# Feed-forward quantization: the rounding unit as a rising square made by ScalarE

**Profiler page.** The page is one execution under the profiler, slowest core; times in us unless marked ns, Lnnn a source line. Parts: engine busy times, 40 slices in busy tenths (PEclk is TensorE's granted clock), DMA queues, the critical chain, the costliest instruction groups (busy, mean ns, idle before and its releaser), DMA issues. The chain is left out here.

```text
span 1859.9 us, 55190 instructions; the slowest of 8 cores (1850.6 to 1859.9 us)
## 1 busy us (share of the span) xinstructions
PE 1652.2 (89%) x24102; PEld 1218.4 (66%) x24102; DVE 1504.7 (81%) x2433; ACT 950.6 (51%) x1465; POOL 395.4 (21%) x349
## 2 busy tenths in 40 slices
PE   6999999999999999678888889997785999999977
PEld 4787878887778887578878766776672334333333
DVE  6888888888887777599999858888677799999827
ACT  4444444444444444366556456554461677777751
POOL 1000000000000000189988724352200000000000
PEclk9999999999999999799999999998895999999988
DMA  5000000000000000300000000000045143333000
GB/s 150 3 3 15 15 14 14 15 13 14 14 11 3 3 4 3 98 1 1 1 1 1 1 21 1 1 1 1 34 168 87 38 62 61 59 56 58 2 2 11
DMA packets 33182, 49.26 MB, mean 26 GB/s; under 512 B 6808, under 2 KB 24864, under 8 KB 31392
## 3 DMA queue, kind: packets, MB, share of 16 engines
q1 hardware_dynamic: 32656, 44.85, 10.7%
q10 hardware_dynamic: 288, 0.89, 0.2%
HBM read 33.13 MB, written 12.32 MB: 24 GB/s over the span
## 5 line engine op out<-in xcount | busy, mean ns | idle before, releaser
L2049 DVE TENSOR_REDUCE soft_pm<-soft_ring 128x1 f32<-128x1024 f32 x256 | 310.4, 1223 | 41.9 <-PE soft_ring L2103 39.1
L2038 ACT ACTIVATE soft_pk<-soft_ring 128x1024 f32<-128x1024 f32 x256 | 260.6, 1026 | 118.9 <-PE soft_ring L2113 118.8
L546 ACT ACTIVATE tay_pk<-tay_sc 128x1024 f32<-128x1024 f32 x64 | 65.8, 1028 | 242.3 <-PE tay_ob L110 241.7
L2139 PE MATMUL soft_acc<-soft_pk,x_V 128*32 128x256 f32 x2048 | 161.6, 393 | 2.1 <-ACT soft_pk L2038 0.9
L538 ACT ACTIVATE tay_qaT<-tay_ring 128x512 f32<-128x512 f32 x128 | 74.9, 602 | 103.6 <-PE tay_ring L621 103.6
L763 POOL TENSOR_TENSOR tay_piece<-tay_piece,tay_inv 128x256 f32<-128x256 f32 (+1 forms) x18 | 11.0, 609 | 407.6 <-DVE tay_inv L759 407.6
L2113 PE MATMUL soft_ring<-soft_q,soft_k 50*128 50x512 f32 x384 | 95.6, 495 | 0.9
L110 PE MATMUL tay_jn<-tay_vt,tay_ka 128*32 128x65 f32 x3968 | 79.6, 222 | 17.2 <-issue 6.9
L2103 PE MATMUL soft_ring<-soft_k,soft_q 48*128 48x512 f32 x384 | 89.5, 465 | 6.1 <-ACT soft_pk L2038 4.2
L110 PEld LDWEIGHTS tay_jn<-tay_vt,tay_ka 128*32 128x32 f32 x3968 | 67.3, 110 | 34.0 <-issue 25.2
L2139 PEld LDWEIGHTS soft_acc<-soft_pk,x_V 128*32 128x32 f32 x2048 | 42.1, 108 | 70.4 <-issue 59.8
(11 more groups left out here) (470 smaller groups left out, 5013.0 us busy)
## 6 DMA issues: line engine op xcount, KB each, us to landing
soft_k<-k SPq DMA_DIRECT2D x72, 128.0 KB, 4.1
k<-pj_parts SPq DMA_DIRECT2D x16, 512.0 KB, 3.3
x_X<-in_x SPq DMA_DIRECT2D x3, 1024.0 KB, 16.4
soft_q<-q SPq DMA_DIRECT2D x93, 32.0 KB, 3.8
quantized<-tay_piece SPq DMA_DIRECT2D x18, 128.0 KB, 1.7
ffn_quant<-quantized SPq DMA_DIRECT2D x6, 384.0 KB, 7.3
x_k<-k SPq DMA_DIRECT2D x18, 128.0 KB, 3.8
x_we<-in_We SPq DMA_DIRECT2D x8, 256.0 KB
```

The costliest lines, as they stand in the source:

```text
L546: act.activation(pk[:, half, :, :], sc[:, :, :], ACT.Square, bias=1.0).then_inc(squared, 1)
L2038: act.activation(pk[:, t % 2, 2 * half:2 * half + 2, :], ring[:, SLOT["sc", t, half], :, :], ACT.Exp).then_inc(exp_done, 1)
L2049: dve.tensor_reduce(pm[h % 2][:, qt, kb:kb + 1], ring[:, SLOT["max", h, qt, kb], :, :], axis=AX.XY, op=ALU.max).then_inc(max_done, 1)
L2139: last = pe.matmul(acc[CG * j:CG * j + CG, QUERIES[part]], g.V[:, tile, h, :], pk[:, t % 2, j, QUERIES[part]], start=s == 0 and part == 0, ...
```

**Starting point.**

| what | value |
|---|---|
| median of two runs | 1910.04 us (1868.74 and 1951.35) |
| the profiled execution's own time | 1861.61 us |
| span of its slowest core | 1859.9 us |
| spans of the 8 cores | 1850.6 to 1859.9 us |
| granted clock, by core | 0.957 to 0.962 |
| PE (TensorE matmul) busy | 1652.2 us, 89% |
| DVE (VectorE) busy | 1504.7 us, 81% |
| ACT (ScalarE) busy | 950.6 us, 51% |
| POOL (GpSimd) busy | 395.4 us, 21% |

**Computes.**

```python
_GRID = [0.0, 0.5, 1.0, 1.5, 2.0, 3.0, 4.0, 6.0]
_MID = [0.25, 0.75, 1.25, 1.75, 2.5, 3.5, 5.0]

def fp4_quant_dequant(x):
    xb = x.reshape(shape[:-1] + (shape[-1] // 16, 16))
    scale = max(max(abs(xb), axis=-1) / 6.0, 1e-12)
    xn = xb / scale
    idx = searchsorted(_MID, abs(xn))
    return (_GRID[idx] * sign(xn) * scale).reshape(shape)

x = x + w_down(silu(gate(layernorm(x))) * up(layernorm(x)))   # each an fp4_linear
```

**Patch.** The unit is no longer built from exponents. ScalarE takes the normalized value itself, squares it with a factor (0.18 x 2^22 times the square), and adds 1.25 x 2^22 in a second activation, whose output is written as fp32r. VectorE's exponent instructions on inputs and products are gone, together with their places in the order. The count of steps of each job is one less, and the constant tile has one column and not two. The weights are quantized as before.

```diff
--- before.py
+++ after.py
@@ -789,16 +789,21 @@
-HALF_UNIT = 1.5 * 2.0 ** 22
+LEAST_UNIT = 1.25 * 2.0 ** 22
+GROWTH = 0.18 * 2.0 ** 22
 def unit_over_least(act, j):
-    j.done(act.activation(j.flat(j.w.e), j.flat(j.w.e), ACT.Relu, bias=j.w.least[:, 0:1], scale=HALF_UNIT))
+    j.done(act.activation(j.flat(j.w.e), j.flat(j.w.v), ACT.Square, scale=GROWTH ** 0.5))
 def unit_from_least(act, j):
-    j.done(act.activation(j.flat(j.w.e), j.flat(j.w.e), ACT.Identity, bias=j.w.least[:, 1:2]))
+    j.done(act.activation(j.flat(j.w.e).bitcast(F32R), j.flat(j.w.e), ACT.Identity, bias=j.w.least[:, 0:1]))
 SCALING = (block_maximum, block_scale, block_inverse)
@@ -810,11 +815,9 @@
 AFTER_ROUNDING = AFTER_NORMALIZING + len(ROUNDING)
 QSTEPS = AFTER_ROUNDING + len(FINISHING)
-EXPONENT = (exponent,)
 UNIT = (unit_over_least, unit_from_least)
 ROUND_UP = (round_up,)
-AFTER_EXPONENT = AFTER_NORMALIZING + len(EXPONENT)
-AFTER_UNIT = AFTER_EXPONENT + len(UNIT)
+AFTER_UNIT = AFTER_NORMALIZING + len(UNIT)
 AFTER_ROUND_UP = AFTER_UNIT + len(ROUND_UP)
 QSTEPS_SHARED = AFTER_ROUND_UP + len(FINISHING)
@@ -967,7 +970,7 @@
         hqT = [Halves(st, f"hqT{i}", [P, FT, P]) for i in range(2)]
         wx = [work_buffers(st, f"x{i}", D // FB) for i in range(3)]
         wh = [work_buffers(st, f"h{i}", IF // FB) for i in range(3)]
-        least, least_ready = st.sb("least", [P, 2]), st.sem("least_ready")
+        least, least_ready = st.sb("least", [P, 1]), st.sem("least_ready")
         for buffers in wx + wh:
             buffers.least = least
         ps_t = st.ps("t", [P, KD, P])
@@ -1021,8 +1024,7 @@
             @block.gpsimd
             def _(pool):
-                for c, v in enumerate((-HALF_UNIT, HALF_UNIT)):
-                    pool.memset(least[:, c:c + 1], v).then_inc(least_ready, 1)
+                pool.memset(least[:, :], LEAST_UNIT).then_inc(least_ready, 1)
                 splitting = g.ssm.make_rests(pool)
                 for i in range(-SCALED, NT + 1):
                     for job, n, done, some in ((product_job, i, AFTER_SCALING, NORMALIZING),
@@ -1047,9 +1049,6 @@
                     dve.wait_ge(xn_ready, n + 1)
                     yield from in_steps(dve, input_job(n, 0), SCALING)
-                def exponents_of_inputs(n):
-                    yield from in_steps(dve, input_job(n, AFTER_NORMALIZING), EXPONENT)
                 def round_inputs(n):
                     yield from in_steps(dve, input_job(n, AFTER_UNIT), ROUND_UP)
@@ -1090,9 +1089,6 @@
                     yield
                     yield from in_steps(dve, product_job(n, 0), SCALING)
-                def exponents_of_products(n):
-                    yield from in_steps(dve, product_job(n, AFTER_NORMALIZING), EXPONENT)
                 def round_products(n):
                     yield from in_steps(dve, product_job(n, AFTER_UNIT), ROUND_UP)
@@ -1101,18 +1097,17 @@
                         part = i + SCALED - 1
                         weight_rests(dve, part * NW // (SCALED - 1), (part + 1) * NW // (SCALED - 1))
-                    own, early, before, scaled, early_in, rounded, turned, out, added = (
+                    own, before, scaled, rounded, turned, out, added = (
                         piece(n) if 0 <= n < NT else iter(()) for piece, n in (
-                            (products, i), (exponents_of_products, i - 1), (round_products, i - 1),
-                            (scale_inputs, i + SCALED), (exponents_of_inputs, i + ROUNDED),
-                            (round_inputs, i + ROUNDED),
+                            (products, i), (round_products, i - 1),
+                            (scale_inputs, i + SCALED), (round_inputs, i + ROUNDED),
                             (rest_of_inputs, i + TURNED - MULTIPLIED), (rest_of_products, i + 1 - MULTIPLIED),
                             (add, i - MULTIPLIED)))
-                    order = (early, early_in, own, turned, own, scaled, own, scaled, own, scaled,
+                    order = (own, turned, own, scaled, own, scaled, own, scaled,
                              rounded, added, before, out, added, out)
                     if i >= NT:
-                        order = early, before, out, out, added, added
+                        order = before, out, out, added, added
                     for piece in order:
                         next(piece, None)
@@ -1150,12 +1145,12 @@
                 def units(job, n):
                     if 0 <= n < NT:
-                        side_by_side([in_steps(act, job(n, AFTER_EXPONENT), UNIT)])
+                        side_by_side([in_steps(act, job(n, AFTER_NORMALIZING), UNIT)])
                 act.wait_ge(shifted, 1)
                 for n in range(NORMED - TURNED):
                     norm(n)
                 splitting = g.ssm.make_highs(act)
-                act.wait_ge(least_ready, 2)
+                act.wait_ge(least_ready, 1)
                 for i in range(-TURNED - 1, NT):
                     if i + TURNED + 1 < 2:
                         part = i + TURNED + 1
```

**Effect.** Run time went down by 1.2%.

The changed kernel takes 1842.67 us, median of 9 runs (1839.13 to 1846.33). The kernel before was run 8 times, with a median of 1867.72 us; the six runs that count took 1859.6 to 1870.85 us, with a median of 1864.61 us. The ratio is 0.9878, with a 95% interval of 0.9857 to 0.9899, so the gain is 1.2%, about 22 us. Slow runs, in which the cores of a die show a clearly lower granted clock (here the two of the kernel before at 1951.35 and 1955.66 us), are left out of every ratio, and because cores at a clock of 0.93 to 0.95 still have longer spans in some of the runs that count, the stage itself is compared too, core by core.

What follows compares the result with a forecast made beforehand. The prediction took VectorE as the bound in the feed-forward: removing its exponents would cut tiles from 8.68 to about 7.85 us, 0.83 us on 32 tiles, 27 us of 1862 us, giving 1835 us, range 1812 to 1862 us.

Steps and rivals of the forecast that it cites:

- VectorE was the limit, and its exponents were what counted: Steady feed-forward: VectorE is busy for all of 52.10 us, six tiles of 8.68 us; removing both exponents saves about 1.4 us a tile.
- Only part of VectorE's time can be had, because TensorE and GpSimd are close behind: Feed-forward tiles: VectorE would need 7.3 us, but TensorE needs 7.5 us and GpSimd 7.9 us, and the three wait for each other.
- 0.83 us saved on each of 32 tiles, 27 us in all: Feed-forward: tiles go from 8.68 to about 7.85 us, which takes 27 us off a kernel of 1862 us.
- the tile after the change, 7.85 us: Steady feed-forward: expected time a tile, slightly under GpSimd's 7.9 us, with VectorE at 7.3 and TensorE at 7.5 us.
- TensorE's 7.5 us and GpSimd's 7.9 us: Feed-forward busy time per tile, 44.86 / 6 and 47.62 / 6; GpSimd's was expected to fall a little.
- such waiting for GpSimd's time: Feed-forward: GpSimd's instructions of one shape take 1264 or 616 ns, so some of its time is waiting, with VectorE in its way.
- 7.3 us: Feed-forward: VectorE's predicted need per tile once 1.4 us of exponents is removed.
- The fill and the drain change little: Start and end of the feed-forward stage: expected to change little, and the other stages not at all.
- The way to a slower kernel, a stall of the rounding or a reload of ScalarE's table: Feed-forward: rounding stalls on GpSimd and ScalarE, or table reloads cost 2.6 us a tile; about 1900 us; over 2% slower: 0.03.
- the starting point of 1862 us: Whole kernel before the change: the time from which the predicted 27 us was taken.

Runs made afterwards that it cites:

- run 8: Not a label but part of "was run 8 times": the kernel before, unchanged, median 1867.72 us; the six runs that count have a median of 1864.61 us.

**Why the prediction was right, and which of its terms were off.**

- **VectorE was the limit, and its exponents were what counted: right.** Before the change VectorE was busy for 100 of 100 us in the middle of the feed-forward. With the new rounding unit in place, but both exponent instructions executed again by VectorE for nobody, the kernel ran at 1.0009 of the time before (0.9976 to 1.0042). This is the main cause of the measured 0.9878: 43.2 us of busy time went off VectorE (286.70 to 243.47 us on core 0). The new arithmetic and the shorter chain from GpSimd to ScalarE brought nothing that the tiles show. Not all of the 43.2 us was the exponents' own work: they took 507 to 930 ns on one and the same shape, and the longer durations are waits for GpSimd.
- **Only part of VectorE's time can be had, because TensorE and GpSimd are close behind: right.** The stage became 21.3 us shorter on that core, half of what was removed. The other half is a wait: VectorE's wait for TensorE's up product grew from 3.4 to 25.0 us. With 8 of the 24 matmuls of gate and up left out, this wait shrank from 15.1 to 0.8 us in 190 us of one core, and the stage took another 16.6 us less, with GpSimd busy for 97.88 of 100 us.
- **0.83 us saved on each of 32 tiles, 27 us in all: too high.** The 31 steps between tiles took 260.6 us before and 241.0 us after, 0.63 us each. The term that was mis-sized is the tile after the change, 7.85 us: in the middle of the stage it took 8.0 us (from 900.26 to 924.32 us for three tiles on core 0), where it had taken 8.68 us before. The prediction took TensorE's 7.5 us and GpSimd's 7.9 us as floors and guessed that the latter would fall. It did fall, to about 7.4 us (92.81% of 8.0 us), yet the tile did not follow it down. Only one tile in three is as short as TensorE allows, 7.58 us; the other two take 7.86 and 8.62 us, and in them VectorE is still busy from end to end, because its roundings and scales are lengthened by GpSimd, by some 3 us in the longest tile (a 704-wide rounding takes 1.75 us in place of 0.88 us when it starts behind a GpSimd instruction). The prediction named such waiting for GpSimd's time and left it out for VectorE's: without it VectorE needs 5.80 us for a tile after the change, not 7.3 us. Moving 0.43 us of GpSimd's work a tile (splitting weights of the next stage) out of the way brought only 0.11 us.
- **The fill and the drain change little: nearly right.** On core 0 the fill, from the shift to the first product, shrank from 21.0 to 19.1 us, and the drain went from 22.2 to 22.6 us. With 19.7 us in the steps that makes the 21.3 us of this core's stage.
- **The way to a slower kernel, a stall of the rounding or a reload of ScalarE's table, did not occur.** No line of VectorE's waits in the middle of the stage names ScalarE's unit. The trace of core 0 has no load of ScalarE's table between 766.1 and 1050.68 us, where the next one takes 1.28 us. ScalarE was busy for 62.52 of 100 us, and the longest gap before its Square in the middle is 0.4 us, a wait for GpSimd's values.
- The measured 1842.67 us lies in the range. The predicted 1835 us was 7.7 us too low: the starting point of 1862 us was 2.6 us below the median of the runs that count (1864.61), and the saving of 27 us was 5 us too large. That the saving was not further off is in part luck, as 2 us of it came from the fill, which the prediction had put at nearly nothing.

**What to carry to other kernels.**

When an engine is busy for all of a stage, taking work off it gains time only down to the next engine's period, so divide every engine's busy time by the number of tiles first, and then add what that engine still waits for in a tile: here 7.4 us of TensorE's work and 0.6 us of waits made 8.0 us. Look at single tiles too: the mean of 8.0 us was made of 7.58, 7.86 and 8.62 us, with different engines full. Check the busy time itself as well: where instructions of one line and one shape have two durations, part of it is waiting for another engine. A quick proof of what the removed work was worth is to put it back with its result unused.

**What the runs showed of the hardware.**

- VectorE's instructions of one shape have two durations in the kernel before too (a 704-wide exponent takes 507 or 930 ns); which of them are long moves when something else is changed. With the products' exponents gone, VectorE's busy time fell by 34.9 us, some 10 us more than the 24.4 us that those instructions took. With all exponents gone, the 44-wide scale, 167 to 172 ns on average in every buffer in the middle before, took 1422 ns in one buffer of three: at 902.51 us it starts under a GpSimd instruction that runs from 902.20 to 903.89 us, and ends at 903.93 us. So even an instruction of 0.17 us can be held for 1.25 us, and the trace counts that as busy time.
- ScalarE's Square without a bias tensor is shorter than the Relu with one that it replaces. Its three lines on 704 columns, after:

```profile
L802 ACT ACTIVATE ffn_h2e<-ffn_h2v 128x704 f32<-128x704 f32 x5 | 3.9, 777 | 0.0
...
L802 ACT ACTIVATE ffn_h0e<-ffn_h0v 128x704 f32<-128x704 f32 x4 | 3.1, 778 | 0.0
L802 ACT ACTIVATE ffn_h1e<-ffn_h1v 128x704 f32<-128x704 f32 x4 | 3.1, 775 | 0.0
```

  The Relu took 868 to 869 ns. ScalarE has room, so this did not count here.

  The Trainium skill, "ScalarE: Activation LUTs", section "What ACT_TABLE_LOAD costs", gives 186 ns + 0.833 ns a column for an activation with immediate scale and bias and about 93 ns more for each pointer operand; by it the estimate is 772 and 865 ns for 704 columns, and the trace agrees, with 775 to 778 and 868 to 869 ns.
